# Inverse square roots of head norms and layer-norm variance: GpSimd power in place of a VectorE step sequence

**Trace summary.** The page is one execution under the profiler, slowest core; times in us unless marked ns, Lnnn a source line. Parts: engine busy times, 40 slices in busy tenths (PEclk is TensorE's granted clock), DMA queues, the critical chain, the costliest instruction groups (busy, mean ns, idle before and its releaser), DMA issues. The chain is left out here.

```text
span 571.0 us, 14452 instructions; the slowest of 8 cores (567.6 to 571.0 us)
## 1 busy us (share of the span) xinstructions
PE 480.7 (84%) x5188; PEld 383.4 (67%) x5188; DVE 510.9 (89%) x1267; ACT 404.3 (71%) x788; POOL 328.4 (58%) x298
## 2 busy tenths in 40 slices
PE   0454878898999898998899899899999899989885
PEld 0242566786776786776777678687677677678774
DVE  0569999999999999999999999999999999999754
ACT  1453566788787787797688878679779688787661
POOL 4224766764775755765755666647577565554600
PEclk9965889999998899899899998899899899999897
DMA  7202100016010034010043011062001030001100
GB/s 231 84 1 110 38 28 25 17 39 199 24 39 16 15 93 144 25 40 16 15 140 112 10 39 29 1 188 74 17 22 31 18 94 29 21 18 30 38 11 11
DMA packets 19890, 30.47 MB, mean 53 GB/s; under 512 B 2286, under 2 KB 12524, under 8 KB 19052
## 3 DMA queue, kind: packets, MB, share of 16 engines
q1 hardware_dynamic: 19676, 27.97, 16.0%
q10 hardware_dynamic: 144, 1.57, 0.9%
HBM read 18.26 MB, written 0.26 MB: 32 GB/s over the span
## 5 line engine op out<-in xcount | busy, mean ns | idle before, releaser
L1060 POOL TENSOR_TENSOR rotated<-rotated,root_y 128x512 f32<-128x512 f32 x96 | 99.3, 1045 | 154.4 <-DVE root_y L586 150.9
L1048 POOL TENSOR_TENSOR rotated<-rotated,turned 128x512 f32<-128x512 f32 x96 | 122.4, 1275 | 22.1 <-DVE turned L680 20.9
L930 ACT ACTIVATE probs<-probs 128x512 f32<-128x512 f32 x48 | 30.3, 631 | 74.3 <-DVE probs L724 74.2
L352 PE MATMUL bank<-w_lo,xs_hi 128*128 128x512 f32 x144 | 70.7, 491 | 5.7 <-DVE turned L680 3.9
L378 PE MATMUL bank<-ident,rotated 128*128 128x128 f32 x384 | 63.4, 290 | 9.9 <-POOL rotated L1060 9.2
L355 PE MATMUL bank<-w_hi,xs_lo 128*128 128x512 f32 x144 | 63.3, 440 | 9.2 <-DVE xs_lo L650 9.0
L427 PEld LDWEIGHTS bank<-pt,vring 128*64 128x64 f32 x1536 | 55.4, 147 | 19.2 <-issue 18.9
L834 ACT ACTIVATE qbd<-bank 64x512 f32<-64x512 f32 x96 | 56.7, 590 | 15.2 <-PE bank L378 14.0
L677 DVE TENSOR_TENSOR rotated<-bank,tab 128x512 f32<-128x512 f32 x96 | 65.3, 681 | 0.3 <-issue 0.3
L680 DVE TENSOR_TENSOR turned<-bank,tab 128x512 f32<-128x512 f32 x96 | 65.2, 679 | 0.0
L685 DVE TENSOR_REDUCE ssq<-squares 128x8 f32<-128x512 f32 x96 | 64.2, 668 | 0.0
(11 more groups left out here) (115 smaller groups left out, 1020.6 us busy)
## 6 DMA issues: line engine op xcount, KB each, us to landing
vring<-vring SPq DMA_DIRECT2D x48, 192.0 KB, 2.5
raw<-in_wqkv SPq DMA_DIRECT2D x5, 1536.0 KB, 9.3
wo<-in_wo SPq DMA_DIRECT2D x6, 512.0 KB, 5.0
w<-in_w SPq DMA_DIRECT2D x6, 341.0 KB
raw<-in_wqkv ACTq DMA_DIRECT2D x1, 1536.0 KB, 10.5
vring<-vring SPq DMA_DIRECT2D x24, 64.0 KB, 2.2
qks<-in_qks SPq DMA_DIRECT2D x6, 128.0 KB, 3.0
w<-in_w SPq DMA_DIRECT2D x6, 128.0 KB
```

The lines of the kernel that those rows point to most:

```text
L352: mm(dst[:], xh, w_lo[:, buf, cols], start=True, stop=False)
L1048: gp.tensor_tensor(x, x, turned[:, n % 2, s, :], ALU.add).then_inc(W.added, 1)
L1060: gp.tensor_tensor(x, x, root_y[:, n % 2, HPC * s:HPC * s + HPC].unsqueeze(2).to_broadcast([128, HPC, DH]), ALU.mult).then_inc(W.normed, 1)
```

**Starting point.**

| | before |
|---|---|
| median of 3 runs | 576.55 us (573.24 to 577.3) |
| span of the profiled execution, slowest core | 571.0 us (cores 567.6 to 571.0) |
| busy: VectorE | 510.9 us, 89% |
| busy: TensorE matmul | 480.7 us, 84% |
| busy: ScalarE | 404.3 us, 71% |
| busy: GpSimd | 328.4 us, 58% |
| VectorE and TensorE in slices 7 to 36 of 40 | 9 tenths; 8 to 9 tenths |

**Task.**

```python
def l2norm(t):
    return t / jnp.maximum(jnp.linalg.norm(t, axis=-1, keepdims=True), 1e-12)
...
q = l2norm(q) * qs          # per token and head, 64 elements
k = l2norm(k) * ksc
...
var = ((x - mu) ** 2).mean(-1, keepdims=True)      # per token, 128 elements
xn = (x - mu) / jnp.sqrt(var + 1e-05) * g + bln
hg = xn @ W1 + b1
a, gate = jnp.split(hg, 2, -1)
return a * jax.nn.gelu(gate, approximate=False) @ W2 + b2
```

**Patch.** The nine steps on VectorE go away. GpSimd clamps the 16 sums with one instruction and raises them to the power -0.5 with another, in each clock; the variance goes to a tile of its own (`f_var`), and a third GpSimd instruction raises it to -0.5 for each unit. The order of GpSimd's loop is changed: what was at the odd clocks' start (`add(n - 1, 1)`, both `norm(n - 1, ...)`) and the scaling of the probabilities moves within the two-clock period.

```diff
@@ -156,9 +156,11 @@
         squares = sb("squares", [128, 2, 2, COLS])
         rotated = sb("rotated", [128, 2, 2, COLS])
         turned = sb("turned", [128, 2, 2, COLS])
-        ssq = sb("ssq", [128, 2, 2 * HPC + 1])
-        root_y = sb("root_y", [128, 2, 2 * HPC + 1])
-        root_t = sb("root_t", [128, 2 * HPC + 1])
+        ssq = sb("ssq", [128, 2, 2 * HPC])
+        root_y = sb("root_y", [128, 2, 2 * HPC])
+        minus_half = sb("minus_half", [128, 1])
+        f_var = sb("f_var", [128, 1])
+        f_root = sb("f_root", [128, 1])
         qbd = sb("qbd", [128, 2, PAIRS, NW, 2, WIN])
         k_t = sb("k_t", [128, RING_V, PAIRS, WIN + TILE])
         probs = sb("probs", [128, 2, 2 * NW, 2 * WIN])
@@ -206,9 +208,9 @@
 
         names = """x_load id_load cload causal_load mload wload wo_load ffn_load qks_load out_done
             stats a_mean a_squared m_step a_normed a_tr a_trc a_qk a_qkc a_sc a_masked a_max a_exp a_rec
-            a_ptr a_ptc a_av a_x1 y_normed y_tr x_first consts pool_zero
+            a_ptr a_ptc a_av a_x1 y_normed y_tr x_first consts pool_zero half_set
             w_hi_ready w_lo_ready tab_ready xs_hi_ready xs_lo_ready
-            q_done k_done v_done sq_done rot_mul added ssq_done var_in root_step normed qt_done kt_done
+            q_done k_done v_done sq_done rot_mul added ssq_done clamped rooted var_in f_rooted normed qt_done kt_done
             qbd_out kt_out halo_out s_done top_done centred exp_done summed total_done scaled
             pt_done pt_out v_out pv_done o_out
             wo_done y_done xc_half fsq_ready var_done rb_done r_copied fn_mul fn_ready
@@ -457,9 +459,8 @@
 
             def root_rows(u):
 
-                wait(pe, W.root_step, ROOT * (CPU * u + 6))
-                r = root_y[:, (CPU * u + 5) % 2, 2 * HPC:2 * HPC + 1]
-                mm(p_f[:, 256:384], r.to_broadcast([128, 128]), ident[:], start=True, stop=True).then_inc(W.rb_done, 1)
+                wait(pe, W.f_rooted, u + 1)
+                mm(p_f[:, 256:384], f_root[:].to_broadcast([128, 128]), ident[:], start=True, stop=True).then_inc(W.rb_done, 1)
 
             def hidden(u, c):
 
@@ -682,37 +683,16 @@
 
             def norms(n, s):
                 wait(dve, W.sq_done, 2 * n + 1 + s)
+                wait(dve, W.rooted, n - 1)
                 v.tensor_reduce(ssq[:, n % 2, HPC * s:HPC * s + HPC],
                                 squares[:, n % 2, s, :].rearrange("p (h d) -> p h d", h=HPC), AX.X, ALU.add
                                 ).then_inc(W.ssq_done, 1)
 
-            def root(n, first, last):
-
-                cols = slice(0, 2 * HPC + (1 if unit_at(n - 5) is not None else 0))
-                s, y, t = ssq[:, n % 2, cols], root_y[:, n % 2, cols], root_t[:, cols]
-                for k in range(first, last):
-                    wait(dve, W.root_step, ROOT * n + k)
-                    if k == 0:
-                        heads = ssq[:, n % 2, 0:2 * HPC]
-                        if n < CLOCKS:
-                            wait(dve, W.ssq_done, 2 * n + 2)
-                            ins = v.tensor_scalar(heads, heads, 1e-24, ROOT_SCALE, ALU.max, ALU.mult)
-                        else:
-                            ins = v.tensor_scalar(heads, heads, 1e-24, None, ALU.max)
-                    else:
-                        if k == 1:
-                            if unit_at(n - 5) is not None:
-                                wait(dve, W.var_in, unit_at(n - 5) + 1)
-                            wait(dve, W.normed, 2 * min(n - 1, CLOCKS))
-                        ins = inverse_root(s, y, t, k)
-                    ins.then_inc(W.root_step, 1)
-
             def variance(u):
 
-                n = CPU * u + 5
                 wait(dve, W.var_done, u + 1)
-                v.tensor_scalar(ssq[:, n % 2, 2 * HPC:2 * HPC + 1], p_f[:, 0:1], LN_EPS, ROOT_SCALE, ALU.add,
-                                ALU.mult).then_inc(W.var_in, 1)
+                wait(dve, W.f_rooted, u)
+                v.tensor_scalar(f_var[:], p_f[:, 0:1], LN_EPS, None, ALU.add).then_inc(W.var_in, 1)
 
             def softmax_top(n):
 
@@ -780,12 +760,8 @@
                         variance(unit_at(n - 6))
                     if unit_at(n - 8) is not None and unit_at(n - 8) + NT < UNITS:
                         split_rows(unit_at(n - 8) + NT)
-                    if n > 0:
-                        root(n - 1, 0, 5)
                     if 1 <= n < CLOCKS + 1:
                         rotate(n - 1, 1)
-                    if n > 0:
-                        root(n - 1, 5, ROOT)
                     if 2 <= n < CLOCKS + 2:
                         softmax_top(n - 2)
                     if unit_at(n - 6) is not None:
@@ -797,26 +773,20 @@
                     if live:
                         rotate(n, 0)
                         norms(n, 1)
-                    root(n, 0, 1)
                     if unit_at(n - 4) is not None:
                         add_attention(unit_at(n - 4))
-                    root(n, 1, 2)
                     if live:
                         rotate(n, 1)
                     if unit_at(n - 6) is not None:
                         gate(unit_at(n - 6), 0)
-                    root(n, 2, 5)
                     if unit_at(n - 6) is not None:
                         gate(unit_at(n - 6), 1)
-                    root(n, 5, 6)
                     if unit_at(n - 6) is not None:
                         gate(unit_at(n - 6), 2)
                     if 1 <= n < CLOCKS + 1:
                         softmax_top(n - 1)
-                    root(n, 6, 7)
                     if unit_at(n - 6) is not None:
                         add_ffn(unit_at(n - 6))
-                    root(n, 7, ROOT)
                 else:
                     if 2 <= n < CLOCKS + 2:
                         softmax_total(n - 2)
@@ -1021,6 +991,8 @@
             gp.memset(vring[0:WIN, 0:CPU, 0, :], 0.0).then_inc(W.pool_zero, 1)
             gp.memset(qbd[:], 0.0).then_inc(W.pool_zero, 1)
             gp.memset(pt[:], 0.0).then_inc(W.pool_zero, 1)
+            gp.memset(minus_half[:], -0.5).then_inc(W.half_set, 1)
+            gp.wait_ge(W.half_set, 1)
 
             def split_weights(layer, c):
 
@@ -1053,8 +1025,24 @@
                                  total[:, n % 2, 1, :].unsqueeze(2).to_broadcast([128, 2 * NW, 2 * WIN]), ALU.mult
                                  ).then_inc(W.scaled, 1)
 
+            def root(n):
+
+                wait(pool, W.ssq_done, 2 * n + 2)
+                heads = ssq[:, n % 2, :]
+                gp.tensor_scalar(heads, heads, 1e-24, None, ALU.max).then_inc(W.clamped, 1)
+                wait(pool, W.clamped, n + 1)
+                gp.tensor_tensor(root_y[:, n % 2, :], heads, minus_half[:].to_broadcast([128, 2 * HPC]), ALU.pow
+                                 ).then_inc(W.rooted, 1)
+
+            def f_rooting(u):
+
+                wait(pool, W.var_in, u + 1)
+                wait(pool, W.rb_done, u)
+                gp.tensor_tensor(f_root[:], f_var[:], minus_half[:], ALU.pow).then_inc(W.f_rooted, 1)
+
             def norm(n, s):
-                wait(pool, W.root_step, ROOT * (n + 1))
+                if s == 0:
+                    wait(pool, W.rooted, n + 1)
                 wait(pool, W.added, 2 * n + 1 + s)
                 x = rotated[:, n % 2, s, :].rearrange("p (h d) -> p h d", h=HPC)
                 gp.tensor_tensor(x, x, root_y[:, n % 2, HPC * s:HPC * s + HPC].unsqueeze(2).to_broadcast(
@@ -1064,25 +1052,28 @@
             for n in range(LAST):
                 live = n < CLOCKS
                 if n % CPU == 0:
-                    if live:
-                        add(n, 0)
-                else:
-                    if 1 <= n < CLOCKS + 1:
+                    if 1 <= n < CLOCKS + 1:
+                        add(n - 1, 0)
+                        root(n - 1)
+                    if unit_at(n - 6) is not None:
+                        f_rooting(unit_at(n - 6))
+                    if 1 <= n < CLOCKS + 1:
+                        norm(n - 1, 0)
                         add(n - 1, 1)
-                    if tables_at(n):
-                        tables(n // (NT * CPU) + 1)
-                    if 1 <= n < CLOCKS + 1:
-                        norm(n - 1, 0)
                         norm(n - 1, 1)
                     if 2 <= n < CLOCKS + 2:
                         scale(n - 2)
                     if live:
                         add(n, 0)
+                        root(n)
                         norm(n, 0)
                         add(n, 1)
                         norm(n, 1)
-                    if 1 <= n < CLOCKS + 1:
-                        scale(n - 1)
+                else:
+                    if 2 <= n < CLOCKS + 2:
+                        scale(n - 2)
+                    if tables_at(n):
+                        tables(n // (NT * CPU) + 1)
                     if chunks_at(n):
                         for c in chunks_at(n):
```

(11 more changed lines are left out.)

**Estimate beforehand.** VectorE sets the pace, TensorE close behind. The period falls from 20.5 to at best TensorE's 18.8 us, 41 us over 24 periods; three quarters taken, 576.5 - 31, about 546 us, 8 times in 10 between 525 and 566.

**After the run.** New time over old: 1.1429, so slower.

| | before | after |
|---|---|---|
| median of 4 runs | 575.0 us | 662.6 us (654.56 to 666.34) |
| ratio after to before | | 1.1429, 95% interval 1.1358 to 1.15: slower |
| busy, slowest core: VectorE | 510.9 us | 386.9 us |
| busy: GpSimd | 328.4 us | 493.1 us |
| busy: TensorE matmul | 480.7 us | 519.8 us |

The slowest core is core 4, at 0.78; on core 7 TensorE was busy for 490.3 us and not 519.8.

A forecast was written before the change was run, and what follows sets the result against it.

The forecast's parts named there:

- VectorE bounds the kernel before, and the nine steps are worth much: VectorE's steady part, busy 96.07 us of 100: removing the root chain saves at most 41 us, TensorE then binding.
- The price of the power: GpSimd's clamp and power of 128x16: 0.3 to 1.2 us each, about 3 us more work per period, which fits.
- GpSimd's fixed order, with the heads waiting behind it: GpSimd's queue: heads now also wait behind its fixed order, so only three quarters of the 41 us were taken.
- The way to the other side: GpSimd's power slow, some 4 us each, three per period: period 25 us or more, about 680 us; slower had chance 0.09.

**Why the prediction was wrong.**

**The main cause.** The kernel became slower, ratio 1.1429, for two reasons of similar size on GpSimd: the price of the power, and the place in GpSimd's order where the split of the next layer's weights was put. (A split is a pair of subtractions that makes the low parts of the weights from the high parts, and it waits until ScalarE has copied those.) Four kernels without VectorE's nine steps have or lack each of the two. The table has the ratio and, in parentheses, the mean span of the cores in one execution:

| ratio to before | split ahead of the odd clock's roots | split where it was before |
|---|---|---|
| power of 16 columns (2.92 us) | 1.1429 (639 us) | 1.0081 (575 us) |
| minimum in its place (0.25 us) | 1.0219 (581 us) | 0.8782 (499 us) |

By the ratios the place of the split costs 0.135 with the power and 0.144 without it, 77 and 82 us of 574, and the power's price costs 0.121 and 0.130, 69 and 75 us. The first ratio holds a part that is neither. In each of the four executions of the changed kernel at least four of the eight cores had a granted clock of only 0.78 to 0.84 and took 646 to 665 us, while its cores at 0.87 and above took 635 to 643 us; why those cores had less clock no run shows. The 639 us are the mean of the four cores at 0.87 in one execution, and the other kernels have 0.90 and more on all cores. By the spans the place costs 64 us with the power and 82 without it, and the price 58 and 76 us. By either measure neither reason alone explains the result, and without both the kernel is faster by 0.122, 70 us (with norms that are not the reference's). The two do not simply add up: 499 + 82 + 76 is 657 us of span against 639 measured.

**VectorE bounds the kernel before, and the nine steps are worth much: right, and understated.** The prediction took 41 us as the most that could be gained, from TensorE's 18.8 us of work in a period (two clocks, one unit) of 20.5. With the split back in its place and the power replaced the kernel gained 70 us. Over one layer a period took 18.0 us where it had taken 21.0 before, with TensorE 98.65% busy at a granted clock of 1.00 where it had been 0.97. So the period before was larger than the 20.5 of the sum, and the 18.8 us were no floor: at a clock of 1.00 they would be 18.2 (an estimate, 18.8 x 0.97), and the rest of the way to 18.0 x 0.9865 = 17.8 us is open. How much of the 70 us the new order of GpSimd's other work gives, beside VectorE's relief, no run separates.

**The price of the power: this term was mis-sized.** The prediction put clamp and power of 16 columns at 0.3 to 1.2 us each, from a product of 512 columns that takes 1.04 us, and so GpSimd at 16 us of work in a period of 19, with room to spare. Measured: clamp 0.25 us, power of 16 columns 2.92 us, power of one column 0.54 us. With two of each and one layer-norm power a period got 6.9 us of GpSimd work, not about 3; with a split pair that makes 20.7 us. With the split back in its old place and all powers kept, GpSimd was busy 95 us in 100, such a period took 21.3 us, and the kernel 578.94 us, 1.0081 of before: the bound had only moved from VectorE to GpSimd, and the gain was all given back. The average alone would have shown it: 13.1 us of work before and 6.9 more are 20.0 us, above the 18.8 at which the prediction put the new period.

**GpSimd's fixed order, with the heads waiting behind it: the right step, priced far too low, and the new place of the split was not read in the diff.** The prediction took a quarter of its 41 us, 10 us, for this; the place of the split costs 64 to 82 us. It counted GpSimd's work and not what its queue waits for. GpSimd works its queue off in order, so that a wait holds up everything behind it, as the 4.31 us below did, and the change put the one GpSimd instruction that waits for a late ScalarE copy in front of a value that TensorE needs at once. In one of the 15 periods with a split GpSimd idled 4.31 us for the copy, then worked 7.5 us (split 2.50, addition 1.26, clamp 0.25, power 2.92, layer-norm power 0.54), and TensorE stood for 6.46 us. With the layer-norm root alone taken out from behind the split the kernel took 614.73 us, 36 us more than with the split moved back, and TensorE waited 38.8 us in 200 for the heads instead. With GpSimd's new order alone and the nine steps still on VectorE it took 24 us more than before (ratio 1.042): the order is harmful by itself, and more so once the powers and the layer-norm root stand in that queue.

**The clock made the stops dearer.** The kernel after on core 7, from the stop on (stretch, its length, then the busy times of TensorE, its weight loads, VectorE, ScalarE and GpSimd, then the granted clock):

```profile
477.70:483.60 5.90, 0.02 (x1) 0.00 (x0) 0.60 (x1) 1.11 (x2) 5.82 (x6) 0.66 0.05 17
484.00:487.50 3.50, 3.32 (x29) 2.57 (x30) 2.08 (x4) 1.39 (x3) 3.42 (x4) 0.50 0.00 0
487.50:491.00 3.50, 3.50 (x33) 3.38 (x30) 2.23 (x5) 2.28 (x5) 2.80 (x4) 0.67 0.26 80
491.00:495.00 4.00, 4.00 (x58) 3.61 (x57) 2.37 (x7) 3.93 (x8) 3.92 (x3) 1.00 0.00 0
```

After 6 us without matmuls TensorE restarted at a granted clock of 0.50, the 1.2 GHz level, and was back at 1.00 some 7 us later. The loss is an estimate from these rows: 3.5 x 0.5 + 3.5 x 0.33 = 2.9 us of full-clock work, in 15 such periods at most 44 us. It is part of what the place of the split costs, not an addition to it; no run separated the clock from the stop. The Trainium skill, page "Advanced Engine Details and Errata", section Clock Domains, says that the array clock is gated to 1.2 GHz when idle; the 0.50 row agrees.

**The way to the other side was named, with a wrong number.** It was a slow power: 4 us each, three per period, 680 us. The 16-column power is slow (2.92 us), but the layer-norm one (0.54 us) is not, and price alone, with the split where it was, makes 578.94 us. That the measured median, 662.6 us, comes near 680 is luck: it got there only with the place of the split, which that sentence did not have.

**What to carry to other kernels.**

Before moving work to a less busy engine, write down its queue in order with what each entry waits for, and look at what stands between the latest-released entry and the first value that another engine needs; here the place of one pair of subtractions, in 15 of 24 periods, cost 64 to 82 us. Price an operation of a new kind on its own: here a power of 16 columns took 2.92 us, nearly three times a product of 512. When the bottleneck engine is relieved, add up the receiving engine's work in the period with the most of it (here 20.7 us, against an average of 20.0), and hold that against the new, shorter period.

**What the runs showed of the hardware.**

- GpSimd's power took 2.92 us for 128x16 and 0.54 us for 128x1. If the time grows evenly between these two widths, the only ones measured, each further column costs (2.92 - 0.54) / 15 = 0.16 us, an estimate. The product of 128x512 takes 1.04 us, the minimum of 128x16 0.25 us.
- Small VectorE steps were dear before the change because some of them were held up beside a GpSimd instruction. The timeline of before, both engines, core 1:

```profile
314.42 2.50 POOL L1030 TENSOR_TENSOR w_lo<-raw,w_hi 128x512 fp32r<-128x512 f32 x2
...
315.84 1.11 DVE L575 TENSOR_SCALAR root_y<-ssq 128x16 int32<-128x16 int32 x1
...
316.87 2.61 POOL L1048 TENSOR_TENSOR rotated<-rotated,turned 128x512 f32<-128x512 f32 x2
...
318.32 1.19 DVE L577 TENSOR_TENSOR root_t<-root_y 128x16 f32<-128x16 f32 x1
319.55 0.17 DVE L579 SCALAR_TENSOR_TENSOR root_t<-root_t,ssq 128x16 f32<-128x16 f32 x1
```

The step in L575 took 1.11 us and ended at 316.95, beside GpSimd's pair that ended at 316.92; the one in L577 took 1.19 us and ended at 319.51, beside the pair that ended at 319.48; the next step, with GpSimd free, took 0.17. Between 100 and 500 us of this core all 283 instructions of the nine steps that met no GpSimd instruction took 0.16 to 0.18 us, and all 61 that met one took 0.48 to 1.20 us, together more than the 283 (54 against 50 us). That is why the nine steps cost more than nine times 0.17 us. The Trainium skill, page "GPSIMD Engine Reference", section Specifications, names contention on the shared SBUF interfaces with VectorE instructions that have two SBUF inputs or run in a 2-port mode; both rows are in line with it, and no run here separated the two kinds of instruction.
